# Two chained low-rank updates on a [8 x 512 x 2048] input: low-rank differences kept, four load slots, and another order of the first loads

### What does this kernel compute?

```python
x = x + (x @ B0[i0].T) @ A0[i0].T            # layer 0, rank 16
x = x + x @ W + (x @ A1[i1]) @ B1[i1]        # layer 1: W is 2048 x 2048, rank 16
```

### What does the change do?

Four things. (1) The differences for batches 6 and 7 are found once, in M1: both operands are loaded, subtracted on 64 partitions, and stored over the first operand in HBM; later uses load the difference. (2) The freed buffer `lr_more` gives two more load slots, so a use is loaded when the split four uses before is done, not two. (3) The splits of the low-rank weights stand one unit earlier, and at one unit of M6 the copy of a correction tile stands before the split of x. (4) The first two half tiles of x are issued by ScalarE rather than between the weights' halves by SyncE, and the first casts, subtractions and matmuls take x before the weights.

```diff
@@ first part: SyncE, ScalarE, VectorE, TensorE
-        for c, w_sem, x_sem in ((0, w_half_loaded, x_half_loaded), (1, w_loaded[0], x_loaded[X11][0])):
+        for c, w_sem in ((0, w_half_loaded), (1, w_loaded[0])):
             sp.dma_start(w_raw[0][:, c:c + 1, :], unit_of(W[A11], 0)[:, c:c + 1, :]).then_inc(w_sem, 16)
-            sp.dma_start(x_raw[X11][:, c:c + 1, :], xT[0, 0, :, 0, c:c + 1, :]).then_inc(x_sem, 16)
...
+        for c, x_sem in ((0, x_half_loaded), (1, x_loaded[X11][0])):
+            act.dma_start(x_raw[X11][:, c:c + 1, :], xT[0, 0, :, 0, c:c + 1, :]).then_inc(x_sem, 16)
+        act.wait_ge(x_half_loaded, 16)
+        act.copy(b_hi[:, 0, :], x_raw[X11][:, 0, :]).then_inc(hi_half, 1)
         act.wait_ge(lo_half, EYE_HALF)
         act.copy(w_hi[0][:, 0, :], w_raw[0][:, 0, :]).then_inc(hi_half, 1)
-        act.wait_ge(x_half_loaded, 16)
-        act.copy(b_hi[:, 0, :], x_raw[X11][:, 0, :]).then_inc(hi_half, 1)
+        act.wait_ge(x_loaded[X11][0], 16)
+        act.copy(b_hi[:, 1, :], x_raw[X11][:, 1, :]).then_inc(x_hi_done, 1)
         act.wait_ge(presum_done, 1)
         act.copy(w_hi[0][:, 1, :], w_raw[0][:, 1, :]).then_inc(w_hi_done, 1)
-        act.wait_ge(x_loaded[X11][0], 16)
-        act.copy(b_hi[:, 1, :], x_raw[X11][:, 1, :]).then_inc(x_hi_done, 1)
...
         eye_half(0)
+        x_half(0)
         w_half(0)
         eye_half(1)
-        x_half(0)
+        x_half(1)
         w_half(1)
-        x_half(1)
         w_add(1)
...
-                for w, x in ((w_hi, b_hi), (w_lo, b_hi), (w_hi, b_lo)):
+                for w, x in ((w_hi, b_hi), (w_hi, b_lo), (w_lo, b_hi)):
@@ second part: plan and GpSimd
-        lr_split_at.setdefault(use[2] - 2, []).append(i)
+        lr_split_at.setdefault(use[2] - 3, []).append(i)
...
+    def lr_in(i):
+
+        return (lr_more if i % 4 > 1 else lr_raw)[:, i % 2, :]
...
-            if i >= 2:
-                pool.wait_ge(lr_ready, LRS + i - 1)
-            pool.dma_start(lr_raw[:, i % 2, :],
-                           lrw[b, :, mq * N:(mq + 1) * N].unsqueeze(0).broadcast_to([4, 2 * R, N])
-                           ).then_inc(lr_loaded[i % 2], 16)
-            if i in less_no:
-                if less_no[i] > 2:
-                    pool.wait_ge(lr_less_done, less_no[i] - 2)
-                pool.dma_start(lr_more[:, less_no[i] % 2, :],
-                               lrw[b, :, (mq + 2) * N:(mq + 3) * N].unsqueeze(0).broadcast_to([4, 2 * R, N])
-                               ).then_inc(lr_more_loaded[less_no[i] % 2], 16)
+                pool.wait_ge(less_stored, 16)
+            if i >= 4:
+                pool.wait_ge(lr_ready, LRS + i - 3)
+            pool.dma_start(lr_in(i), lrw[b, :, mq * N:(mq + 1) * N].unsqueeze(0).broadcast_to([4, 2 * R, N])
+                           ).then_inc(lr_loaded[i % 4], 16)
+
+        def load_less():
+
+            pool.wait_ge(lr_ready, LRS)
+            for pair in first.region_free(first.RAWS + 2):
+                pool.wait_ge(*pair)
+            for half, dst in enumerate((lr_raw, lr_more)):
+                pool.dma_start(dst[:P // 2, :, :].rearrange("p h n -> p (h n)"),
+                               lrw[6:8, :, half * 2 * N:(half + 1) * 2 * N].rearrange("b r n -> (b r) n")
+                               ).then_inc(lr_loaded[2 * half], 16)
+
+        def store_less():
+            pool.wait_ge(lr_less_done, LESSES + 1)
+            pool.dma_start(lrw[6:8, :, 0:2 * N].rearrange("b r n -> (b r) n"),
+                           lr_raw[:P // 2, :, :].rearrange("p h n -> p (h n)")).then_inc(less_stored, 16)
...
+                if n == unit(M1, 8):
+                    load_less()
+                if n == unit(M1, 12):
+                    store_less()
                 for i in range(len(lr_plan)):
-                    if n == (lr_split_of[i - 2] + 1 if i > 1 else unit(M2, 5 + 2 * i)):
+                    if n == (lr_split_of[i - 4] + 2 if i > 3 else unit(M2, 5 + 2 * i)):
                         load_lr(i)
@@ second part: ScalarE
-            if i in less_no:
-                act.wait_ge(lr_less_done, less_no[i])
-            else:
-                act.wait_ge(lr_loaded[i % 2], 16 * (i // 2 + 1))
-            act.copy(lr_w[:, i % 4, :], lr_raw[:, i % 2, :]).then_inc(lr_hi_done, 1)
+            act.wait_ge(*lr_came(i))
+            act.copy(lr_w[:, i % 4, :], lr_in(i)).then_inc(lr_hi_done, 1)
...
+                if n == unit(M6, 4):
+                    for s in lr_to_read(n, 1, "hbm"):
+                        lr_copy(s)
                 if n // 2 + 1 < LAST // 2:
                     x_split(n // 2 + 1, n % 2)
...
-                for s in lr_to_read(n, 1, "hbm"):
-                    lr_copy(s)
+                if n != unit(M6, 4):
+                    for s in lr_to_read(n, 1, "hbm"):
+                        lr_copy(s)
@@ second part: VectorE
-        def lr_less(i):
-
-            dve.wait_ge(lr_loaded[i % 2], 16 * (i // 2 + 1))
-            slot = less_no[i] % 2
-            dve.wait_ge(lr_more_loaded[slot], 16 * ((less_no[i] + 1) // 2))
-            dve.tensor_tensor(lr_raw[:, i % 2, :], lr_raw[:, i % 2, :], lr_more[:, slot, :], ALU.subtract
+        def less():
+
+            for half in range(2):
+                dve.wait_ge(lr_loaded[2 * half], 16)
+            dve.tensor_tensor(lr_raw[:P // 2, :, :], lr_raw[:P // 2, :, :], lr_more[:P // 2, :, :], ALU.subtract
                               ).then_inc(lr_less_done, 1)
...
-                for i in lr_split_at.get(n, []):
-                    if i in less_no:
-                        lr_less(i)
+                if n == unit(M1, 10):
+                    less()
```

More of the change, by code:

```diff
@@ L106, in one_level @@
     BANKS, RAWS, STAGES = 5, 4, 4
-    W_HALF, X_HALF = 1, 2
-    EYE_HALF, W_LO_HALF, X_LO_HALF = 1, 2, 3
+    X_HALF, W_HALF = 1, 2
+    EYE_HALF, X_LO_HALF, W_LO_HALF = 1, 2, 3
     def at(n):
@@ L1369, in first_units @@
                     else:
-                        pe.wait_ge(hi_half, X_HALF)
+                        pe.wait_ge(hi_half, W_HALF)
                     for t in range(4):
@@ L1453, in one_level @@
     part.val_hi_done, part.val_ready, part.lr_hi_done, part.lr_ready = val_hi_done, val_ready, lr_hi_done, lr_ready
-    part.g_stored = g_stored
+    part.g_stored, part.lr_less_done = g_stored, lr_less_done
     part.late_t2_stored, part.LATE_T2S = late_t2_stored, len(LATE_T2)
@@ L1602, in two_level @@
     for i, use in enumerate(lr_plan):
-        lr_split_at.setdefault(use[2] - 2, []).append(i)
+        lr_split_at.setdefault(use[2] - 3, []).append(i)
     lr_split_of = {i: n for n, uses in lr_split_at.items() for i in uses}
-    less_no = {i: v + 1 for v, i in enumerate(i for i, use in enumerate(lr_plan) if use[0] > 5 and use[1] < 2)}
     lr_bank, lr_before, last_in = {}, {}, [None, None]
@@ L1747, in two_level @@
     in_loaded = [sem(f"in_loaded{i}") for i in range(2)]
-    lr_loaded = [sem(f"lr_loaded{i}") for i in range(2)]
-    lr_more_loaded = [sem(f"lr_more_loaded{i}") for i in range(2)]
+    lr_loaded = [sem(f"lr_loaded{i}") for i in range(4)]
+    less_stored = sem("less_stored")
     j_loaded = [sem(f"j_loaded{i}") for i in range(2)]
@@ L1767, in two_level @@
     fin_done = sem("fin_done")
-    lr_less_done = sem("lr_less_done")
+    lr_less_done, LESSES = first.lr_less_done, 2
     lr_mm_done = sem("lr_mm_done")
@@ L1842, in r_ready, with lr_came @@
         return r_free(r - 2)
+    def lr_in(i):
+        return (lr_more if i % 4 > 1 else lr_raw)[:, i % 2, :]
+    def lr_came(i):
+        return lr_loaded[i % 4], 16 * (i // 4 + (1 if i % 2 else 2))
     def lr_w_free(i):
@@ L1939, in load_lr @@
             if i == 0:
-                pool.wait_ge(lr_ready, LRS)
-                for pair in first.region_free(first.RAWS + 2):
-                    pool.wait_ge(*pair)
-            if i >= 2:
-                pool.wait_ge(lr_ready, LRS + i - 1)
-            pool.dma_start(lr_raw[:, i % 2, :],
-                           lrw[b, :, mq * N:(mq + 1) * N].unsqueeze(0).broadcast_to([4, 2 * R, N])
-                           ).then_inc(lr_loaded[i % 2], 16)
-            if i in less_no:
-                if less_no[i] > 2:
-                    pool.wait_ge(lr_less_done, less_no[i] - 2)
-                pool.dma_start(lr_more[:, less_no[i] % 2, :],
-                               lrw[b, :, (mq + 2) * N:(mq + 3) * N].unsqueeze(0).broadcast_to([4, 2 * R, N])
-                               ).then_inc(lr_more_loaded[less_no[i] % 2], 16)
+                pool.wait_ge(less_stored, 16)
[15 more added lines that the diff above has]
+                           lr_raw[:P // 2, :, :].rearrange("p h n -> p (h n)")).then_inc(less_stored, 16)
         def load_j(v):
@@ L2428, in lr_split @@
             dve.wait_ge(lr_hi_done, LRS + i + 1)
-            dve.tensor_tensor(lr_w[P // 2:P, i % 4, :], lr_raw[P // 2:P, i % 2, :],
+            dve.tensor_tensor(lr_w[P // 2:P, i % 4, :], lr_in(i)[P // 2:P, :],
```

### What did one profiled run look like?

The page is one execution under the profiler, slowest core; times in us unless marked ns, Lnnn a source line. Parts: engine busy times, 40 slices in busy tenths (PEclk is TensorE's granted clock), DMA queues, the critical chain, the costliest instruction groups (busy, mean ns, idle before and its releaser), DMA issues.

```text
span 1301.6 us, 15461 instructions
## 1 busy us (share of the span) xinstructions
PE 1289.3 (99%) x5694; PEld 1065.6 (82%) x5694; DVE 953.3 (73%) x1027; ACT 460.0 (35%) x542; POOL 163.2 (13%) x278
## 2 busy tenths in 40 slices
PE   9999999999999999999999999999999999999997
PEld 7888888888888888888888888887888888888876
DVE  5547757456785686877578766868898887788997
ACT  3422222223235432233232443334433344444451
POOL 3001120111033210002102100111000111100021
PEclk9999999999999999999999999999999999999999
DMA  8886877669999875578978473563865977768478
GB/s 279 289 301 203 299 248 251 219 215 336 373 339 223 275 243 193 194 251 294 360 250 305 144 256 130 189 247 119 251 222 210 377 251 214 220 173 250 122 201 204
DMA packets 87837, 316.33 MB, mean 243 GB/s; under 512 B 15682, under 2 KB 15682, under 8 KB 81362
## 3 DMA queue, kind: packets, MB, share of 16 engines
q1 hardware_dynamic: 61298, 246.44, 54.3%
q0 software_dynamic: 26464, 68.90, 19.4%
HBM read 213.48 MB, written 102.83 MB: 243 GB/s over the span
## 4 chain that ended last, share of the span: by engine, by line
PE 92%; DVE 3%; DMA 3%; issue 1%; ACT 1%; POOL 0%; SPq 0%; DVEq 0%; ACTq 0%
PE ps L1411 45%; PE ps L2590 36%; PE ps L1346 3%; PE ps L1304 2%; PE ps L2539 2%; PE ps L1325 1%; DMA out_y<-stage 1%; PE ps L2525 1%; DMA x_raw<-in_xT 1%; DMA out_y<-stage_all 1%; DMA lr_more<-lrw 1%; DVE xq L2314 0%; PE ps L1383 0%; DVE w_lo L2327 0%; DVE stage L2361 0%
## 5 line engine op out<-in xcount | busy, mean ns | idle before, releaser
L1411 PE MATMUL ps<-b_hi,w_hi 128*128 128x512 f32 x880 | 342.5, 389 | 0.0
L1411 PE MATMUL ps<-b_hi,w_lo 128*128 128x512 f32 x880 | 342.4, 389 | 0.0
L1411 PE MATMUL ps<-b_lo,w_hi 128*128 128x512 f32 x880 | 342.3, 389 | 0.0
L2590 PE MATMUL ps<-b_lo,w_hi 128*128 128x512 f32 x784 | 259.2, 389 | 0.0
L2590 PE MATMUL ps<-b_hi,w_hi 128*128 128x512 f32 x784 | 257.6, 389 | 1.3 <-DVE stage L2361 1.3
L2590 PE MATMUL ps<-b_hi,w_lo 128*128 128x512 f32 x784 | 257.4, 389 | 0.0
L1411 PEld LDWEIGHTS ps<-b_lo,w_hi 128*128 128x128 f32 x880 | 165.2, 188 | 34.4
L1411 PEld LDWEIGHTS ps<-b_hi,w_lo 128*128 128x128 f32 x880 | 165.2, 188 | 34.3
L1411 PEld LDWEIGHTS ps<-b_hi,w_hi 128*128 128x128 f32 x880 | 165.2, 188 | 34.3
L2160 ACT CAST w_hi<-wq 128x1024 fp32r<-128x1024 f32 x98 | 103.4, 1056 | 202.2 <-PE ps L2590 189.3
L2590 PEld LDWEIGHTS ps<-b_hi,w_hi 128*128 128x128 f32 x784 | 147.0, 188 | 32.5 <-DVE stage L2361 2.1
(11 more groups left out here) (201 smaller groups left out, 1288.6 us busy)
## 6 DMA issues: line engine op xcount, KB each, us to landing
wq<-w_ops SPq DMA_DIRECT2D x28, 1024.0 KB, 5.0
x_raw<-in_xT SPq DMA_DIRECT2D x55, 512.0 KB, 6.8
w_raw<-in_W SPq DMA_DIRECT2D x54, 512.0 KB, 6.4
xq<-in_xT SPq DMA_DIRECT2D x44, 512.0 KB, 5.8
out_y<-stage POOLq DMA_DIRECT2D x38, 512.0 KB, 6.3
w_sum<-x_raw SPq DMA_DIRECT2D x24, 512.0 KB, 7.7
out_y<-stage_all POOLq DMA_DIRECT2D x48, 256.0 KB, 6.5
wq<-w_sum SPq DMA_DIRECT2D x12, 1024.0 KB, 7.5
```

The lines of the kernel that those rows point to most:

```text
L1411: last = pe.matmul(bank[:, :], w[n % 2][:, c, t * P:(t + 1) * P], x[:, 2 * j + c, :], start=(j == 0 and c == 0 and w is w_hi and x is b_hi ...
L2590: last = pe.matmul(out, w[:, h, c, col:col + P], b[:, 2 * (q % 2) + c // 2, c % 2, :], start=(po in (Q1, Q2, Q5, Q3) and i == 0), stop=(i ...
```

### What were the times without the change?

| what | value |
|---|---|
| time, median of 3 runs | 1304.64 us |
| the profiled execution: its time / its span | 1303.52 us / 1301.6 us |
| TensorE busy | 1289.3 us (99%) |
| VectorE busy | 953.3 us (73%) |
| ScalarE busy | 460.0 us (35%) |
| GpSimd busy | 163.2 us (13%) |
| traffic with HBM | 316.33 MB, 243 GB/s |

### What was expected?

The prediction took TensorE, busy for 99% of the span, to bound the kernel. It summed 0.7 (start) + 0.7 (third product of the second part) + 1.8 (last product) = 3.2 us off 1304.64, so 1301.4 us, range 1299.6 to 1303.8.

### What happened to the run time?

Run time went down by 0.53%.

The changed kernel takes 1296.95 us (median of 6 runs, 1296.15 to 1297.59) against 1304.26 us (6 runs, 1302.63 to 1306.35): a ratio of 0.9947, 95% interval 0.9937 to 0.9958, or about 6.9 us (the two medians are 7.3 us apart). The profiled execution's span is 1294.9 us against 1301.6 us, 6.7 us less.

A forecast was written before the change was run, and what follows sets the result against it.

The forecast's parts named there:

- all three places: TensorE's idle stretches at the start, the second part's third product and the last product: 0.7, 0.7 and 1.8 us to win.
- the term for the last product: Last matmul product: four fewer VectorE subtractions and loads four uses ahead were to win 1.8 of 2.3 us of TensorE waits.
- a late load hold back VectorE's subtraction: Last product: a load issued after the split two uses before lands 6.53 us later and holds back the next subtraction.
- the two listed waits of 1.3 and 1.0 us: Last product: TensorE waits for two VectorE additions, of which 1.8 of 2.3 us was counted as won.
- VectorE's busy share: Last product: VectorE, busy 18.68 of 20.60 us, stays busy, so only 1.8 of 2.3 us was counted.
- The third product: Second part: TensorE waits 0.8 us for ScalarE's copy of a correction tile; putting that copy first wins 0.7 us.
- The loads, the subtraction and the store that were added: First product of the second part: two loads, one subtraction, one store; VectorE has room there, so nothing counted.
- The start: Before the second unit TensorE waits 0.9 us for the cast of x; loading that x earlier wins 0.7 us.
- The way to slower: Last product: earlier splits find loads not landed, ScalarE blocks its weight casts, TensorE idles; about 1307.5 us, slower chance 0.05.

### Why was the prediction wrong?

The direction and all three places were right; the sum was too small, 3.2 us for a measured 6.9 us, and 1296.95 us lies below the range. The step that failed is the term for the last product, which was too small by half, and the tail, which had no term.

**Main cause of the measured outcome.** It is the rework of the low-rank loads, differences and splits in the last product, about 4.8 of the 6.9 us. With that rework alone undone the kernel took 1301.43 us, ratio 0.9986 to the kernel before, where the changed kernel has 0.9947. By the traces of these two, 2.8 us of it is idle TensorE in the last product and 2.3 us is tail. The forecast had a late load hold back VectorE's subtraction. That wait was 0.4 us; what its gain left out is ScalarE, which runs its list in order (with two load slots in place of four, a low-rank cast waited 3.95 us for its load, and VectorE waited 3.5 us for the bank copy behind it). Before, it stood 16.9 us at low-rank casts for VectorE's subtractions and 4.8 us for a load, and VectorE waited 5.0 us for the weight casts and bank copies behind them. In the changed kernel no low-rank cast waits for a load or a subtraction, and VectorE waits 1.9 us for ScalarE.

Of the parts of the rework, going back to two load slots cost 2.3 us, work of the size of the four subtractions on VectorE 1.3 us, and the old unit of the splits 1.2 us. Each has an interval of 0.0012 to 0.0014 of the ratio (1.6 to 1.8 us) to either side, so the last two are not clear of noise, and the order is not sure. With all three put back at once the kernel took 1300.15 us, 3.5 us more than the changed one. Shown is thus that the rework makes most of the gain and that late loads, through ScalarE, are a part of it; what the waits for the subtractions cost by themselves, and whether the loads of the second operands cost anything, is not shown (1.3 us is left for both).

**The last product: 1.8 us forecast, 3.48 us measured.** The forecast took the two listed waits of 1.3 and 1.0 us, 2.3 us, and cut them to 1.8 us because VectorE stays busy. Both halves of that were off. Over the whole product, 370 spacings of TensorE's matmuls take 83.88 us; the excess over that was 3.96 us before and is 0.48 us after.

- The listed waits are not what a wait costs. Where nothing waits, matmuls of 512 columns start 0.227 us apart, but each row lasts 0.389 us, an end that the profile models, and an idle time is counted from that end. Behind a gap the next start is also 0.08 to 0.11 us late. From start to start the 1.28 us wait cost 1.57 us, the 1.04 us wait 1.28 us, and three gaps too short to be listed, or listed at 0.2 us, cost 0.43, 0.24 and 0.30 us: 3.8 us to be won, and one gap of 0.5 us is left after. On this the Trainium skill, "TensorE: Matmul & The Clock Gate", section "Step-by-step: what each phase is for", says that one matmul's drain overlaps the next one's fill, so that a stream is spaced by its columns alone while an isolated matmul takes longer. The trace agrees as to the spacing, 0.227 us a start; the 0.389 us of a row is the profile's model and bears out nothing by itself.
- VectorE's busy share was no reason for a discount. In one stretch of the last product it had 18.68 of 20.60 us and now has 19.55 of 20.00 us, while TensorE has all 20.00 us. Over the whole product it has 2.50 us less work, and its waits for ScalarE went from 5.0 to 1.9 us. With work of the size of the four subtractions put back on a spare tile, VectorE was as busy as before the change, and the kernel was 1.3 us slower than the changed one, not 4.8 us.

**The tail: nothing forecast, 1.43 us measured.** GpSimd issues its last store when VectorE's last additions are done. As VectorE runs less late in the last product, that is 6.26 us ahead of the last matmul, not 4.47 us. So 0.97 MB and not 1.73 MB moves after that matmul. Over the eight traces the tail is 5.9 to 6.9 us where that store comes under 4.7 us ahead of the last matmul, 5.5 to 6.0 us at 5.4 to 5.9 us, and 4.7 us at 6.26 us. What is left to store at the last matmul goes the same way: 1.65 to 1.75 MB, 1.16 to 1.32 MB and 0.97 MB. That the store's time sets the tail is read from this order, not from a run that moved the store by itself, and it is not all: the kernel before and the one with the rework undone issued the store equally early (4.47 and 4.48 us) and had tails of 6.12 and 6.94 us. SyncE issues the very last stores behind it: its last two of `uq`, of 256 KB each, took 4.0 us to land before and 2.7 us after (medians). The Trainium skill, "DMA: Bandwidth & Descriptors", section "Issuing engines are not separate DMA queues", says that transfers of all issuing engines run on the same 16 DMA engines and interleave; the two landing times agree with that.

**The third product: 0.7 us forecast, 1.03 us measured.** The mechanism held: ScalarE's copy of a correction tile stood behind a split that waited for VectorE. Two kernels with the old low-rank scheme and the new start differ in nothing but this copy: with the copy moved the wait was gone (495.38 us for the second part up to the last product, as in the changed kernel), and with the copy at its old place it was there (496.46 us). The listed 0.8 us again cost 0.2 us more from start to start. The loads, the subtraction and the store that were added to the first product of the second part cost nothing, as forecast: this stretch is 495.38 us with them and without them.

**The start: 0.7 us forecast, 0.76 us measured** in the pair of traces. The forecast had the load of the second unit's x issued one issue earlier; it was two, 2.68 us for 3.63 us. With the new start alone the second part began 0.66 us earlier, and the kernel took 1302.84 us against 1303.48 us, a ratio of 0.9993 (0.9984 to 1.0002), not clear of noise by time alone. In seven traces with the new start the second part begins between 710.06 and 711.19 us, so the size of this gain varies by a microsecond from one execution to the next.

**The way to slower** (earlier splits find their loads not landed) did not come about: loads ran four uses ahead, and ScalarE has no wait for a low-rank load in the last product. With the slots back at two it shows: 11.4 us of such waits, one of them 7.2 us long, and yet the kernel was 2.3 us slower than the changed one, so TensorE did not idle for a whole landing. The price given for it, 1307.5 us, is also a slip of addition: a landing of 6.53 us on top of the forecast 1301.4 us makes 1307.9 us.

### What carries over to other kernels?

Where an engine works through its list in order, a small side job that waits (here a cast for a correction term) delays all main work behind it; look at what stands behind a wait, not only at what waits. Price a stall of TensorE by the starts of its matmuls on either side and not by the listed idle time, and look for the gaps that the list leaves out. When an engine that feeds the last stores has been running late, count the tail too: catching up in the last stage can be paid a second time at the end.

### What did the runs show of the hardware?

The same 26 warm-up matmuls of 128 columns took 4.62 to 5.91 us from one execution to the next, while the granted clock is listed as 1.00, the 2.4 GHz level; single rows are listed at 274 to 583 ns. In the profiled execution of the changed kernel they took 5.91 us, and TensorE's first product matmul began at 7.12 us, although its operands had been cast by 6.18 us. VectorE busy for 19.55 of 20.00 us held TensorE up by nothing: it was busy for all 20.00 us.
